# Probabilities transposed by VectorE and DMA, and a new order of batches, in a gated cross-attention kernel

## The diff under test

- The probabilities are normalised on ScalarE and no longer transposed by TensorE. VectorE transposes each 32 x 32 block (`turn`), and 16 transfers from SBUF to SBUF per batch, each 32 partitions of 2 KB, put the blocks on their partitions (`move_blocks`), once all four tiles are turned. The split of the result reads `moved` with a rearranged pattern.
- The scores of batch b+1 run before most of `gate_c` and `context` of batch b, and `gate_x` of batch b+1 before its `attend`. The loops are unrolled, and the banks are dealt anew.
- In batch 0 each k-slice of x^T serves both xw and all four tiles of `gate_x` when it comes in; w_mem is loaded by ScalarE's queue.
- The remainders of x^T go from GpSimd to VectorE, all fused sums but the last tile's of the last batch to GpSimd.

```diff
+            def move_blocks(b):
+                sp.wait_ge(turned_done, TN * (b + 1))
+                for i in range(NQ):
+                    for q in range(NQ):
+                        sp.dma_start(moved[q * Q:(q + 1) * Q, i, :, :, :],
+                                     turned[i * Q:(i + 1) * Q, q, :, :, :]).then_inc(moved_done, 16)
...
+            for b in range(B):
+                load_rows(b)
+                if b > 0 and b + 1 < B:
+                    load_ctxt(b + 1)
+                if b + 1 < B:
+                    load_ctx(b + 1)
+                if b + 2 < B:
+                    load_xt(b + 2)
+                store_rows(b, 0)
+                if b + 1 < B:
+                    move_blocks(b + 1)
+                for i in range(1, len(pieces(b))):
+                    store_rows(b, i)
...
-            def transposes(b, n):
-                pe.wait_ge(prob_ready, TN * b + n + 1)
-                for m in range(KM):
-                    ms = slice(m * P, (m + 1) * P)
-                    last = nc.tensor.transpose(tile_bank[n][:, ms], prob[:, n, ms], ident[:, :])
-                last.then_inc(pt_done, 1)
...
+            def normalise(b, n):
+                act.wait_ge(inv_done, TN * b + n + 1)
+                nc.scalar.activation(prob[:, n, :], prob[:, n, :], ACT.Copy, scale=inv_sum[:, n:n + 1])\
+                    .then_inc(prob_ready, 1)
+
+            def pt(b):
+                act.wait_ge(moved_done, MOVES * (b + 1))
+                for u in range(KM):
+                    first_part(pt_hi[:, u, :].rearrange("p (t i c) -> p t i c", t=TN, i=NQ),
+                               moved[:, :, u, :, :].rearrange("p i t c -> p t i c"), pt_hi_done)
...
+            for k in range(2):
+                first_xw(k)
+                pe.wait_ge(wg1_ready, k + 1)
+                for n in range(TN):
+                    gate_x_part(n, k)
+            first_xw(2)
+            first_xw(3)
+            pe.wait_ge(wg1_ready, 3)
+            gate_x_part(0, 2)
+            gate_x_part(1, 2)
+            scores(0)
+            gate_x_part(2, 2)
+            gate_x_part(3, 2)
+            pe.wait_ge(wg1_ready, 4)
+            for n in range(TN):
+                last = gate_x_part(n, 3)
+            last.then_inc(xt_used, 1)
+            gate_weights()
+
+            for b in range(B):
+                if b == 0:
+                    pe.wait_ge(wgm_ready, KE)
+                attend(b)
+                if b < LAST:
+                    xw(b + 1)
+                    gate_c(b, 0)
+                    context(b, 0)
+                    scores(b + 1)
+                    for n in range(1, TN):
+                        gate_c(b, n)
+                        context(b, n)
+                    for n in range(TN):
+                        if b + 1 == LAST and n == TN - 1:
+                            break
+                        last = gate_x(b + 1, n)
+                    if b + 1 < LAST:
+                        last.then_inc(xt_used, 1)
+                else:
+                    gate_x(b, TN - 1)
...
-                nc.vector.tensor_scalar(prob[:, n, :], prob[:, n, :], inv_sum[:, n:n + 1], None, ALU.mult)\
-                    .then_inc(prob_ready, 1)
+
+            def turn(b, n):
+                dve.wait_ge(prob_ready, TN * b + n + 1)
+                nc.vector.transpose(turned[:, :, :, n, :].rearrange("p q u c -> p u q c"),
+                                    prob[:, n, :]).then_inc(turned_done, 1)
```

More of the change, by code:

```diff
@@ L29 @@
 P = 128
+Q = 32
 EPS = 1e-6
@@ L48, in bass_gated_cross_attention @@
     E = w_mem.shape[2]
-    KD, KE, KM, TN = D // P, E // P, M // P, N // P
+    KD, KE, KM, TN, NQ = D // P, E // P, M // P, N // P, P // Q
     SCALE = float(D) ** -0.5
[L53 to L56, removed]
+    LAST = B - 1
+    assert N == 512 and M == 512 and D == 512 and KE == 2 and TN == 4 and KM == 4
+    WHOLE = [(n, slice(0, D)) for n in range(TN)]
+    HALVES = WHOLE[:-1] + [(TN - 1, slice(0, D // 2)), (TN - 1, slice(D // 2, D))]
     def pieces(b):
-        return LAST_PIECES if isinstance(b, int) and b == B - 1 else TILES
-    assert N == 512 and M == 512 and D == 512 and KE == 2 and TN == 4 and KM == 4
+        return HALVES if b == LAST else WHOLE
+    MOVES = 16 * NQ * NQ
     with ExitStack() as stack:
@@ L175, in bass_gated_cross_attention @@
         rows_done = sem("rows_done")
-        stored = [sem(f"stored{i}") for i in range(len(LAST_PIECES))]
-        zero_done = sem("zero_done")
-        ident_done = sem("ident_done")
+        stored = [sem(f"stored{i}") for i in range(len(HALVES))]
         warm_done = sem("warm_done")
@@ new lines, in load_ctxt, with load_ctx, load_rows @@
+            def load_ctxt(b):
+                sp.wait_ge(ctxt_ready, KE * b)
+                sp.dma_start(ctxt_raw[:, :, :], ctx_t[b]).then_inc(ctxt_loaded, 16)
+            def load_ctx(b):
+                sp.wait_ge(ctx_ready, 2 * b)
+                sp.dma_start(ctx_raw[:, :, :], ctx[b]).then_inc(ctx_loaded, 16)
+            def load_rows(b):
+                if b:
+                    for i in range(TN):
+                        sp.wait_ge(stored[i], 16 * b)
+                sp.dma_start(rows[:, :, :], x[b].rearrange("(t p) d -> p t d", p=P)).then_inc(x_loaded, 16)
@@ L213, in _ @@
[L213 to L225, removed]
@@ L263, in finish_rows @@
[L263 to L278, removed]
+                nc.gpsimd.tensor_tensor(rows[:, n, cols], z[:, n, cols], rows[:, n, cols], ALU.add)\
+                    .then_inc(fused_done, 1)
@@ new lines, in root @@
+            def root(b, i):
+                n, cols = pieces(b)[i]
+                pool.wait_ge(mean_done, TN * b + i + 1)
+                before = eps[:, :]
+                if cols.start > 0:
+                    pool.wait_ge(eps_done, TN * b + i)
+                    before = mean_eps[:, i - 1:i]
+                nc.gpsimd.tensor_tensor(mean_eps[:, i:i + 1], mean_sq[:, i:i + 1], before, ALU.add)\
+                    .then_inc(eps_done, 1)
+                if cols.stop == D:
+                    pool.wait_ge(eps_done, TN * b + i + 1)
+                    nc.gpsimd.tensor_tensor(rstd[:, n:n + 1], mean_eps[:, i:i + 1], minus_half[:, :],
+                                            ALU.pow).then_inc(rstd_done, 1)
@@ L296, in _ @@
-            finish_rows(B - 1)
+            for b in range(B):
+                pool.wait_ge(x_loaded, 16 * (b + 1))
+                fuse(b, 0)
+                root(b, 0)
+                if b + 1 < B:
+                    remainders_of_ctx(b + 1)
+                for i in range(1, TN - 1):
+                    fuse(b, i)
+                    root(b, i)
+                if b < LAST:
+                    fuse(b, TN - 1)
+                for i in range(TN - 1, len(pieces(b))):
+                    root(b, i)
+                if b + 2 < B:
+                    remainders_of_ctxt(b + 2)
@@ L304, in _ @@
                 act.wait_ge(wm_loaded[min(k, 2)], 16)
[L305 to L310, removed]
-                nc.scalar.activation(ctxt_hi[:, e, :], ctxt_raw[:, e, :], ACT.Copy).then_inc(ctxt_hi_done, 1)
@@ L328, in next_operands, with ctxt, ctx_parts, xw @@
                 for k in range(KD):
[L329 to L345 removed]
+                    first_part(xt_hi[:, k, :], xt_raw[:, k, :], xt_hi_done)
+            def ctxt(b):
+                act.wait_ge(ctxt_loaded, 16 * (b + 1))
+                if b:
+                    act.wait_ge(scores_done, TN * b)
+                for e in range(KE):
+                    first_part(ctxt_hi[:, e, :], ctxt_raw[:, e, :], ctxt_hi_done)
+            def ctx_parts(b):
+                act.wait_ge(ctx_loaded, 16 * (b + 1))
+                if b:
+                    act.wait_ge(ct_done, KE * b)
+                for i in range(2):
+                    ks = slice(2 * i, 2 * i + 2)
+                    first_part(ctx_hi[:, ks, :], ctx_raw[:, ks, :], ctx_hi_done)
+            def xw(b):
                 for e in range(KE):
@@ new lines, in _ @@
+            x_and_wm(0)
+            gate_x_weights(0)
+            x_and_wm(1)
+            gate_x_weights(1)
+            x_and_wm(2)
+            x_and_wm(3)
+            gate_x_weights(2)
+            gate_x_weights(3)
+            ctxt(0)
+            xw(0)
+            for n in range(TN):
+                act.wait_ge(wg2_loaded[n // 2], 16)
+                first_part(wg2_hi[:, n, :], wgt_raw[:, KD + n, :], wg2_hi_done)
+                exp(0, n)
+                if n > 0:
+                    normalise(0, n - 1)
@@ new lines, in _ @@
+            normalise(0, TN - 1)
+            ctx_parts(0)
+            act.wait_ge(wmt_loaded, 16)
+            for e in range(KE):
+                nc.scalar.activation(wmt_hi[:, e, :], wmt_raw[:, e, :], ACT.Copy, scale=0.5)\
+                    .then_inc(wmt_hi_done, 1)
+            ctxt(1)
+            for e in range(KE):
+                act.wait_ge(wgm_done, e + 1)
+                first_part(wgm_hi[:, e, :], wgm_bank[e][:, :], wgm_hi_done)
```

(224 more changed lines are left out.)

386 lines of the change are left out of this document (124 added, 262 removed).

## What the kernel has to compute

```python
memory_proj = einsum('bme,de->bmd', memory, W_mem)
scores = einsum('bnd,bmd->bnm', hidden_states, memory_proj) / sqrt(D)
attn = softmax(scores, axis=-1)
memory_context = einsum('bnm,bmd->bnd', attn, memory_proj)
gate_input = concatenate([hidden_states, memory_context], axis=-1)
gate = sigmoid(einsum('bnf,df->bnd', gate_input, W_gate) + b_gate)
fused = hidden_states + gate * memory_context
out = fused * rsqrt(mean(fused**2, axis=-1) + 1e-6) * norm_w
```

## Where the time went without the edit

| | value |
|---|---|
| time, median of 3 | 182.19 us |
| span of the profiled execution | 180.4 us |
| PE busy | 169.7 us, 94%, 774 matmuls |
| PEld busy | 138.5 us, 77% |
| DVE busy | 90.3 us, 50% |
| ACT busy | 77.6 us, 43% |
| POOL busy | 74.0 us, 41% |
| chain that ended last, share of PE | 85% |
| chain that ended last, L467 (transposes) | 3% |
| chain that ended last, DMA of w_gate_t | 4% |
| HBM read, written | 16.25 MB, 4.19 MB |

### Profiler output for the unedited kernel

How to read it: one execution, slowest core, us unless ns; L and a number is a source line. 1 busy time by engine, 2 the same in 40 slices (tenths; PEclk the granted TensorE clock), 3 DMA queues, 4 the chain that set the end, 5 groups by cost and what they waited for, 6 DMA issues and landing times.

```text
span 180.4 us, 2303 instructions
## 1 busy us (share of the span) xinstructions
PE 169.7 (94%) x774; PEld 138.5 (77%) x774; DVE 90.3 (50%) x154; ACT 77.6 (43%) x161; POOL 74.0 (41%) x85
## 2 busy tenths in 40 slices
PE   7689998999999999999999999999999999999950
PEld 2458887888888888888888888888888888888840
DVE  0564499225468275402667285212676384213683
ACT  2568378730354144463452154463554062212550
POOL 1005078993286000198694000298693000000682
PEclk9999999999999999999999999999999999999997
DMA  4999960300004396000004594000015420000014
GB/s 135 259 394 413 390 273 0 116 0 0 0 5 172 89 385 285 0 4 0 0 0 174 148 423 184 0 0 0 0 39 191 161 78 0 0 0 0 2 58 174
DMA packets 8167, 20.54 MB, mean 114 GB/s; under 512 B 736, under 2 KB 1248, under 8 KB 7776
## 3 DMA queue, kind: packets, MB, share of 16 engines
q1 hardware_dynamic: 8160, 20.45, 30.8%
HBM read 16.25 MB, written 4.19 MB: 113 GB/s over the span
## 4 chain that ended last, share of the span: by engine, by line
PE 85%; DVE 5%; DMA 4%; SPq 2%; issue 1%; ACT 1%; POOL 1%; POOLq 0%; DVEq 0%
PE work L401 16%; PE work L402 16%; PE work L400 16%; PE gate L400 12%; PE gate L402 12%; PE gate L401 12%; DMA wgt_raw<-w_gate_t_dram 4%; PE work L467 3%; DVE prob L592 3%; DVE neg_max L585 1%; SPq L191 1%; SPq L194 1%; POOL mean_eps L273 1%; DVE wg_lo L571 0%; ACT wg_hi L308 0%
## 5 line engine op out<-in xcount | busy, mean ns | idle before, releaser
L260 POOL TENSOR_TENSOR rows<-v,rows 128x512 f32<-128x512 f32 x12 | 15.5, 1293 | 41.3 <-DVE v L604 41.2
L242 POOL TENSOR_TENSOR ctxt_lo<-ctxt_raw,ctxt_hi 128x512 fp32r<-128x512 f32 x8 | 10.7, 1354 | 50.9 <-ACT ctxt_hi L324 37.6
L400 PE MATMUL gate<-wg_hi,xt_hi 128*128 128x512 f32 x64 | 25.7, 402 | 0.1
L402 PE MATMUL gate<-wg_hi,xt_lo 128*128 128x512 f32 x64 | 25.0, 391 | 0.0
L401 PE MATMUL gate<-wg_lo,xt_hi 128*128 128x512 f32 x64 | 24.9, 390 | 0.0
L333 ACT ACTIVATE z<-z 128x512 f32<-128x512 f32 x16 | 10.1, 632 | 26.7 <-DVE z L597 26.7
L352 ACT ACTIVATE prob<-work,neg_max 128x512 f32<-128x512 f32 x16 | 11.0, 688 | 22.4 <-DVE neg_max L585 22.2
L571 DVE TENSOR_TENSOR ct_lo<-work,ct_hi 128x512 fp32r<-128x512 f32 x8 | 5.5, 692 | 25.3 <-ACT ct_hi L372 25.3
L585 DVE TENSOR_REDUCE neg_max<-work 128x1 f32<-128x512 f32 x16 | 11.0, 690 | 13.2 <-PE work L402 12.8
L571 DVE TENSOR_TENSOR pt_lo<-work,pt_hi 128x512 fp32r<-128x512 f32 x16 | 10.2, 683 | 11.7 <-ACT pt_hi L360 11.7
L604 DVE SCALAR_TENSOR_TENSOR v<-z,work 128x512 f32<-128x512 f32 (+1 forms) x17 | 11.1, 656 | 8.8 <-ACT z L333 8.5
(11 more groups left out here) (81 smaller groups left out, 379.9 us busy)
## 6 DMA issues: line engine op xcount, KB each, us to landing
rows<-x_dram SPq DMA_DIRECT2D x4, 1024.0 KB, 5.5
out_dram<-rows SPq DMA_DIRECT2D x15, 256.0 KB, 2.1
xt_raw<-x_t_dram SPq DMA_DIRECT2D x3, 1024.0 KB, 7.1
wgt_raw<-w_gate_t_dram SPq DMA_DIRECT2D x4, 512.0 KB, 9.2
ctxt_raw<-ctx_t_dram SPq DMA_DIRECT2D x4, 512.0 KB, 8.4
ctx_raw<-ctx_dram SPq DMA_DIRECT2D x4, 512.0 KB, 8.5
xt_raw<-x_t_dram SPq DMA_DIRECT2D x4, 256.0 KB, 4.6
wmt_raw<-w_mem_t_dram SPq DMA_DIRECT2D x1, 512.0 KB, 11.0
```

The source lines that it names most:

```text
L242: nc.gpsimd.tensor_tensor(lo, raw, hi.bitcast(F32), ALU.subtract).then_inc(ready, slices)
L260: nc.gpsimd.tensor_tensor(rows[:, n, cols], v[:, n % 2, cols], rows[:, n, cols], ALU.add)\
L400: nc.tensor.matmul(bank, w_hi, m_hi, start=start, stop=False)
L402: return nc.tensor.matmul(bank, w_lo, m_hi, start=False, stop=stop)
```

## On the chip

The kernel now needs 22.9% more time.

The changed kernel takes 224.4 us (median of 4, 223.66 to 225.26) against 182.24 us: ratio 1.229, 95% interval 1.223 to 1.236. It is 42 us slower where 3.7 us less was forecast, and far outside the range.

A forecast was written before the change was run, and what follows sets the result against it. TensorE was taken to bound the kernel. Terms of -7.0, -1.0, -1.0, +4.5 and +1.0 sum to -3.5 us, so 182.2 becomes 178.7, stated as 178.5 us, range 175.0 to 182.5.

The forecast's parts named there:

- the 64 transposes: Transposes removed from TensorE, 0.87 us for eight, to save 7.0 us.
- In batches 1 and 2 the way is hidden: Batches 1 and 2: softmax, turning and moving take about 17.5 us against 84 matmuls, 19.1 us, so no wait shows.
- The bubble in batch 0: Batch 0: 13.2 us or somewhat more through VectorE and DMA, 9.5 us of matmuls to fill it; 4.5 us added.
- The end of the softmax: After a batch's last score: maximum, exponential, normalising and turning, 0.7 us each, counted as 3 us in batch 0.
- a forecast of 1 us: Last batch: one gate_x kept back, 72 matmuls, 16.4 us, to cover the way; about 1 us shows.
- The clock: A clock lowered after the first bubble adds to the time; named only in the 186 us case, no size given.
- The rival of the forecast: Transfers or turned blocks take some 3 us more per batch, four bubbles, lowered clock: about 186 us; chance of slower 0.11.
- filling gaps in batch 0: Start of batch 0: sharing slices of x^T between xw and gate_x gives back 1.0 of 2.0 us idle.
- its softmax waiting: Batch 0: about 1 us of waiting for the softmax goes.
- The tail: End of the kernel: 6.5 us, to stay about as before.

## Review

### Why the prediction was wrong

**The main cause.** The kernel became 42.2 us slower because TensorE came to wait 35.5 us, where it had hardly waited before, and ran at half clock behind the waits, some 10 us more by an estimate from the steps between its matmuls; the 64 transposes gave 7 us back. Two causes set most of these waits. The larger is a load issued late by program order: with the load of the context issued ahead of the block transfers instead of behind the row stores, and nothing else altered, 224.4 us became 201.0 us. The other is the issue of sixteen transfers per batch on one queue: with four of sixteen left, 205.4 us; with both edits 184.9 us. What the two leave is a wait of 4.2 us in batch 0, behind the softmax and the short rest of the way, and 1.7 us in the last batch.

**"In batches 1 and 2 the way is hidden" failed, by looking at one path only.** The forecast compared one chain (softmax, turning, moving; 17.5 us) with the 19.1 us of matmuls beside it. For that chain it was 3 us too low: from the last score to attend batch 1 took 20.4 us, and 1.25 us showed; in batch 2 1.55 us. But behind attend TensorE needs a second thing, xw of the next batch, which the new order moves up. Its x^T is split on ScalarE behind the split of that batch's context, which nothing needs before its scores. SyncE issued that context's load behind three row stores, the wait for their landing and a 1 MB load, and ScalarE stood in order before it. It cost 8.64 and 8.91 us, and 0.21 us each once the load went out early. The order of the two programs shows all of it; the forecast never followed the loads' places in SyncE's program. That the kernel before loaded in the same order was no proof of safety: there the load was issued 31 us before the xw that it held up here.

**The bubble in batch 0 was the right mechanism at less than half its size.** Forecast: 13.2 us from the last score to the attended context, with 9.5 us of matmuls to fill it, so 4.5 us. (The forecast's own difference is 3.7 us; the rest was its margin.) Measured: the last score's matmul starts at 26.3 us, `attend` at 47.0 us, 20.6 us, and the wait is 10.73 us. Two terms were too small. The end of the softmax was taken as one tile's 3 us; the last tile was turned at 34.0 us, 7.4 us behind the end of the last score. VectorE's program holds maximum, reciprocal and turning in one order, ScalarE's exponential and normalising in another, and the timeline shows what they make together: behind a tile's maximum come its exponential, the normalising and turning of the tile before it, and only then the next tile's maximum, about 2.75 us a tile.

```profile
24.05 0.69 DVE L642 TENSOR_REDUCE neg_max<-work 128x1 f32<-128x512 f32 x1 [0.69 <-PE work L459]
...
26.20 0.71 DVE L651 STREAM_TRANSPOSE turned<-prob 128x512 f32<-128x512 f32 x1 [1.39 <-ACT prob L367]
26.84 0.65 DVE L642 TENSOR_REDUCE neg_max<-work 128x1 f32<-128x512 f32 x1
...
28.95 0.71 DVE L651 STREAM_TRANSPOSE turned<-prob 128x512 f32<-128x512 f32 x1 [1.39 <-ACT prob L367]
...
33.24 0.71 DVE L651 STREAM_TRANSPOSE turned<-prob 128x512 f32<-128x512 f32 x1 [0.79 <-ACT prob L367]
```

The first row above is the maximum of the second tile, the next the turning of the first. The forecast took the chain of the kernel before to stay on TensorE from 12.9 us on. It does not; in batch 0 it runs over VectorE's softmax, though TensorE, with other work at hand, stood only 0.6 us:

```profile
21.48 0.69 DVE neg_max L585
...
28.85 0.66 PE work L467 x4
```

And an issue was priced at 0.42 us, that of a load from HBM; the block transfers went out every 0.63 us, and the last landed 11.5 us after the first was begun, for a forecast of 8.8 us. That it is the issues and not the bytes is shown: with the context loaded early, sixteen transfers of a quarter of the size left the time at 199.3 us (201.0 with all bytes), four of full size brought it to 184.9 us. This second term alone was too small in the later batches too: in the last the way from the last score to attend was 20.9 us for a forecast of 17.5, and the wait 4.41 us for a forecast of 1 us.

**The clock was named as a danger and left out of the sum.** Behind an idle stretch of 10.7 us the next 5 us held 12 matmuls at a granted clock of 0.52, near the lower level of 1.2 GHz, and the 8 us after them held 37 at 1.00. With the four long waits filled by matmuls of zeros the mean clock rose from 0.899 to 0.981 and the kernel took 216.9 us, 7.5 us less, though no data came sooner. The rival of the forecast, "the transfers or blocks take some 3 us more, every batch shows a bubble and the clock falls, 186 us", had the size of that term right, the transfers' way being 2.7 us longer than forecast, and every batch did show a wait. Its time was too low, since it knew nothing of the late load.

**Start and tail gave nothing back.** The forecast took 1 us off for filling gaps in batch 0 and 1 us for its softmax waiting. The first slice of x^T landed at 5.3 us instead of 4.4 us, beside transfers of w_mem and gate weights now issued with it (that they delayed it is not shown); the first xw began at 6.3 us instead of 5.4 us. At 7 to 10.7 us the clock read 0.56 and matmuls started 0.43 us apart, where the kernel before read 1.00. That is not the order's doing alone: with the same order at the start, and the context loaded early, the profiled execution read 1.00 from 6.3 to 11 us, with 19 matmuls in place of 13. The tail was forecast as unchanged at 6.5 us; the last matmul starts at 214.7 us of 223.1 us, 8.4 us before the end, against 6.7 us in the kernel before (173.67 of 180.4). In it VectorE scaled a tile's rows for 1.74 us in place of 0.74 us, and the products of the last two half tiles stood behind it.

**What was right.** The 64 transposes did go, worth 7.0 us by the chain before. That saving shows in no total: with the context loaded early and only four transfers of sixteen the kernel still took 184.9 us, 1.3% (0.9 to 1.7%) more than before. Its trace holds waits of 5.9 us before attend and a tail of 8.4 us, 1.7 us longer, which together outweigh the 7 us. That balance was not taken apart by runs, nor was a kernel tried in which no wait is left, so whether the change can win once every block is moved is open.

### What to carry to other kernels

When an order of work is changed, write down for every place where the bounding engine may wait all that it needs there, and follow each back through the programs of the engines that run in order, the queue that issues loads above all: a load behind a store that waits for something late is as late as that store. Count transfers as well as bytes: where many small ones stand on a path, their issues add up one after the other, and the last one's landing comes on top. A wait of the bounding engine costs more than its length when its clock falls behind it.

### What the runs showed of the hardware

An SBUF-to-SBUF transfer of 32 partitions by 2 KB held SyncE for 0.59 us, and the next began 0.63 us behind it; with a quarter of the bytes the 0.59 us stayed. A load of 256 KB from HBM held it for 0.42 us. The transfer landed in 2.0 us, and in 1.8 us with a quarter of the bytes.

VectorE's scaling of rows (two operands in SBUF) took a median of 1.76 us in the changed kernel and 0.75 us in the one before. The long ones stand beside GpSimd's work. From the timelines of VectorE and of GpSimd in the changed kernel:

```profile
68.68 1.80 DVE L682 SCALAR_TENSOR_TENSOR rows<-rows,rstd,normw 128x512 f32<-128x512 f32 x1
...
91.20 0.75 DVE L682 SCALAR_TENSOR_TENSOR rows<-rows,rstd,normw 128x512 f32<-128x512 f32 x1 [0.71 <-POOL rstd L284]
...
215.14 1.74 DVE L682 SCALAR_TENSOR_TENSOR rows<-rows,rstd,normw 128x512 f32<-128x512 f32 x1 [0.78 <-POOL rstd L284]
```

```profile
68.64 3.00 POOL L254 TENSOR_TENSOR ctx_lo<-ctx_raw,ctx_hi 128x512 fp32r<-128x512 f32 x2 [1.13 <-ACT ctx_hi L316]
...
215.07 1.26 POOL L270 TENSOR_TENSOR rows<-z,rows 128x512 f32<-128x512 f32 x1
```

The two long ones shown began 0.04 and 0.07 us after a GpSimd operation on two SBUF operands, the short one with GpSimd idle. So it is for all fifteen scalings of a whole tile: the ten of 1.74 to 1.80 us each began less than 0.1 us after such an operation and ended 0.55 us behind its end; the five of 0.74 to 0.75 us began with none running. The Trainium skill (SBUF — State Buffer, Who interferes with whom) states that a VectorE instruction with two SBUF inputs contends with a GpSimd instruction that reads SBUF; the trace agrees, at 1.0 us each, but no run here separated the two.
